# Filled stacks, shared diagonal steps of maxima, and a second batch rotated by ScalarE and GpSimd

## The chip, the cores and the metric

The kernel runs on all 8 cores of one Trainium2 chip. Each core works alone on 2 of the 16 sequences; nothing passes between cores. The metric is the device time of the slowest core in microseconds (us), the median of the runs.

## The reference

For x of shape (16, 1024, 256) in float32:

- `xn = layernorm(x)`.
- Attention on xn: `qkv = xn @ w_qkv.T + b_qkv`, 16 heads of 16 dimensions, q and k rotated (rotary embedding), scores `q.k / 4`, causal mask, softmax over the keys, times v, then `@ w_out.T + b_out`.
- A second branch on xn: `xn @ base_w.T + base_b`, plus twice a sum over 8 experts of `softmax(router) * (xn @ lora_A) @ lora_B`.
- The result is `x + attention + second branch`.

The scores have 1024 x 1024 entries a head, of which the causal half is needed, for 2 x 16 heads a core.

## The kernel before, in words

**Quads.** A core has 2 sequences (batch 0 and 1) of 16 heads. Four heads make a quad, so there are 8 quads, numbered 0 to 7; quads 0 to 3 are batch 0. For a quad two things are done with the scores, one after the other: first the row maxima of the scores are found (steps MAX), then the scores are computed again, transposed, with the maximum already subtracted, and ScalarE takes the exponential (steps E), and the values are weighted (steps PV).

**Stacks.** For each quad the rotated q and k lie in tiles `qs` and `ks` (three sets, used in turn, line L431 and L435 load them). Two heads share a tile's partitions: one in rows 0 to 63, one in rows 64 to 127 (a "half" of 64 rows). In a half, rows 0 to 47 hold three copies of 16 rows: each number is split in a high part and what is left over, and high x high, low x high, high x low are summed in one product over 48 rows (`STACK`). Rows 48 and 49 hold the row maximum (in `qs`, written by DMA from `mrow`, L459 and L464) and ones (in `ks`, L517), so steps E use 50 rows (`MROWS`). Rows 50 to 63 are not used. The matmul of the upper half and the one of the lower half are issued next to each other and fill two PSUM banks.

**MAX.** `MAXES` (L55) lists 20 steps a quad: for each block of 128 queries the keys in two parts of up to 512. Up to 256 keys wide, both pairs of heads share one step, else each has its own. `max_scores` (L692) issues the products (L707), and, where the step has the diagonal block, four masking products (L714) that add -1e30 above the diagonal: an identity of 64 rows times a mask of 64 rows, 128 columns for each pair of heads, twice, since the 128 rows of the mask are reached in two pieces of 64. The halves of both tiles that sit on other partitions are made by DMA (`other_halves`, L520, step ID). `reduce_scores` (L997, instruction L1005) takes the maxima on VectorE from both PSUM banks into `pmax`. When a quad is through, `row_max` (step RM, L1020) joins the parts, TensorE transposes (MT, L690), VectorE splits the result (MT, L1030 and L1032), and SyncE's queue writes it to row 48 of the stack (MR).

**E and PV.** 18 steps E a quad (L737, exponential L871) write to ten buffers `pt`, used in turn; GpSimd zeroes the entries above the diagonal in steps M (L1148, L1153); PV (L759) accumulates in PSUM, ScalarE copies it out (EV, L875), and SyncE's queue takes it to `oc` and the sums to `su` (H); VectorE inverts the sums (RC, L1039), and through DRAM they come back as factors `sc` (S1, S2), by which GpSimd scales (SC, L403). Then the output product follows (O, L664).

**Projections.** T transposes the normalised rows (L590), V and QK project (L622, L602), F is the second branch (L650, L651). A projection QK.b.n is rotated by four products with sine and cosine and two sums in one of three tiles `rot`; then `hi` rounds (ScalarE, L851), `lo` subtracts (L369), and both are written to DRAM. VectorE rotates straight from PSUM (L946 to L952). For n of 4 to 7 of batch 1 ScalarE first copies with the bias (QA, L846) and GpSimd multiplies in SBUF (L1164, L1165).

**Order.** Nothing is scheduled at run time. `ORDER` (L98) is a list of steps for each engine, written out by a planner and kept in the file, and `BANKS` (L154) says which of the 8 PSUM banks each step of TensorE fills. Each engine runs its list in order; a step waits on semaphores for what it reads, and for the step before in its banks.

Of the kernel before, what the change touches and what calls it, by code (L numbers as in the profile page):

```python
# [7 lines left out]
B = BATCH // CORES  # L8
# [17 lines left out]
MROWS = STACK + HL  # L26
ROWS64 = 64
PAIRS = QH // 2
# [31 lines left out]
NMAX0 = sum(1 for m in MAXES if m[0] < HBLK)  # L60
# [25 lines left out]
def steps(text):  # L86
# [109 lines left out]
def attention_ffn_block(nc, x_in, wqk_in, bqk_in, wv_in, bvb_in, br_in, base_in, wout_in, lora_in, bo_in, bb_in, angles_in, out):  # L196
# [9 lines left out]
    with ExitStack() as ctx:  # L206
# [133 lines left out]
        def fr(ap):  # L340
            return ap.bitcast(f32r)
# [74 lines left out]
        def load_stack(eng, b, g, qk, half=None):  # L416
# [4 lines left out]
            if q >= SETS:  # L421
                eng.wait_ge(*done("pe", "E", q - SETS, region_order(q - SETS)[-1]))
# [149 lines left out]
        def _(pe):  # L572
# [119 lines left out]
            def max_scores(q, m):  # L692
# [4 lines left out]
                if (q, m) == (0, 0):  # L697
                    pe.wait_ge(mask_landed, 16 * 4)
# [560 lines left out]
```

## Time and profile before

| what | value |
| --- | --- |
| median of 3 runs | 320.65 us (320.22 to 665.86) |
| profiled execution | 318.38 us |
| its span on the slowest core (core 3) | 315.5 us |
| spans of the 8 cores | 309.8 to 315.5 us |
| busy: TensorE, VectorE, ScalarE, GpSimd | 300.8, 235.6, 180.8, 117.3 us |

The span is the time from the first to the last instruction of a core. Busy is the time in which an engine has an instruction under way; matmuls are pipelined and their ends modelled, so a busy TensorE may have room. A matmul's place in the stream is better read from its start and the next one's.

### The profile page before, as it was taken

The page shows a single profiled execution, that of the slowest core. Times are in us where ns is not written, and L with a number is a line of the kernel's source. Part 1 is how long each engine was busy: PE and PEld are TensorE (multiplying, and loading weights), DVE is VectorE, ACT ScalarE, POOL GpSimd, SP SyncE. Part 2 cuts the span into 40 slices and gives each one's busy share as a digit, 9 for nine tenths or more (in the row PEclk, how much of TensorE's full clock was granted, in tenths as well). Part 3 has the DMA queues.
Part 4 walks back from the last instruction along what each step waited for, and adds up shares of the span by engine and source line. Part 5 has one row for each costly group of instructions (what it writes and reads, how often), then busy time and mean ns, then how long its engine had stood idle before and what let it go on. Part 6 is the DMA issues. An engine that isn't in the chain of part 4 may idle for free.

```text
span 315.5 us, 6183 instructions; the slowest of 8 cores (309.8 to 315.5 us)
## 1 busy us (share of the span) xinstructions
PE 300.8 (95%) x2338; PEld 173.7 (55%) x2338; DVE 235.6 (75%) x315; ACT 180.8 (57%) x216; POOL 117.3 (37%) x183
## 2 busy tenths in 40 slices
PE   5999999999999999999999999998999999998995
PEld 4666586456746575545445445544754445542474
DVE  4749898797896888989987988995788798542023
ACT  2325035216464446865877796765448879898610
POOL 5314954209926089503302304503122033126600
PEclk9999999997999999999999999999999999999799
DMA  6904758681186005903851850229066011022103
GB/s 150 281 29 127 173 160 225 166 184 28 43 219 117 0 2 109 238 29 84 181 144 24 162 161 8 64 61 168 22 137 155 15 25 53 4 67 75 35 0 133
DMA packets 22656, 32.00 MB, mean 101 GB/s; under 512 B 6948, under 2 KB 12708, under 8 KB 22628
## 3 DMA queue, kind: packets, MB, share of 16 engines
q1 hardware_dynamic: 22116, 30.84, 39.7%
q10 hardware_dynamic: 512, 0.79, 1.1%
q8 instruction: 18, 0.29, 0.4%
q14 instruction: 10, 0.08, 0.1%
HBM read 18.57 MB, written 10.60 MB: 92 GB/s over the span
## 4 chain that ended last, share of the span: by engine, by line
PE 76%; DMA 7%; DVE 5%; ACT 5%; SPq 3%; issue 2%; POOL 1%; POOLq 0%; DVEq 0%; ACTq 0%
PE psum L759 18%; PE psum L707 11%; PE psum L737 10%; PE psum L602 9%; PE psum L622 5%; PE psum L650 5%; PE psum L714 4%; DVE pmax L1005 4%; ACT pt L871 4%; PE psum L664 4%; DMA su<-oev 3%; DMA sc<-rsum_dram 2%; PE psum L651 2%; PE psum L590 2%; SPq L464 1%
## 5 line engine op out<-in xcount | busy, mean ns | idle before, releaser
L1005 DVE TENSOR_REDUCE pmax<-psum 128x2 f32<-128x1024 f32 (+3 forms) x160 | 172.0, 1113 | 33.1 <-PE psum L714 20.9
L871 ACT ACTIVATE pt<-psum 128x1024 f32<-128x1024 f32 x144 | 142.3, 1029 | 63.1 <-PE psum L737 62.1
L759 PE MATMUL psum<-pt,v_aug 128*17 128x512 f32 (+3 forms) x768 | 78.3, 496 | 1.5 <-ACT pt L871 1.2
L707 PE MATMUL psum<-ks,qs 48*128 48x512 f32 (+3 forms) x384 | 69.1, 384 | 2.2 <-DVE pmax L1005 1.1
L737 PE MATMUL psum<-qs,ks 50*128 50x512 f32 (+3 forms) x384 | 67.2, 389 | 2.6 <-ACT pt L871 0.7
L1153 POOL TENSOR_SCALAR_AFFINE_SELECT pt<-pt 128x256 f32<-128x256 f32 (+1 forms) x48 | 23.0, 482 | 98.7 <-ACT pt L871 98.4
L737 PEld LDWEIGHTS psum<-qs,ks 50*128 50x128 f32 x384 | 33.2, 186 | 40.9 <-ACT pt L871 13.9
L707 PEld LDWEIGHTS psum<-ks,qs 48*128 48x128 f32 x384 | 34.4, 184 | 32.7 <-ACT pt L871 11.1
L714 PE MATMUL psum<-maskr,identr 64*128 64x128 f32 (+1 forms) x384 | 35.4, 261 | 0.0
L714 PEld LDWEIGHTS psum<-maskr,identr 64*128 64x128 f32 x384 | 33.9, 187 | 2.3
L602 PE MATMUL psum<-xnT,wqk 128*128 128x512 f32 x64 | 29.8, 600 | 0.0
L1148 POOL TENSOR_SCALAR_AFFINE_SELECT pt<-pt 128x256 f32<-128x256 f32 x64 | 24.3, 407 | 12.7 <-ACT pt L871 12.1
L759 PEld LDWEIGHTS psum<-pt,v_aug 128*17 128x17 f32 x768 | 14.7, 96 | 25.9 <-issue 19.5
L622 PE MATMUL psum<-wv,xnT 128*128 128x272 f32 x64 | 18.8, 449 | 0.0
L602 PEld LDWEIGHTS psum<-xnT,wqk 128*128 128x128 f32 x64 | 11.5, 190 | 11.3 <-issue 11.0
L650 PE MATMUL psum<-base,xnT 128*128 128x256 f32 x64 | 16.8, 386 | 0.0
L995 DVE TENSOR_TENSOR x<-psum,x 128x512 f32<-128x512 f32 x14 | 9.6, 688 | 9.6 <-PE psum L664 6.3
L369 POOL TENSOR_TENSOR rot<-rot 128x1024 f32<-128x1024 f32 x6 | 14.3, 2384 | 6.5 <-ACT rot L851 6.5
L622 PEld LDWEIGHTS psum<-wv,xnT 128*128 128x128 f32 x64 | 13.7, 222 | 3.7 <-ACT pt L871 0.4
L822 ACT ACTIVATE xnT<-psum 128x512 f32<-128x512 f32 x8 | 4.6, 597 | 16.3 <-PE psum L590 16.3
L403 POOL TENSOR_TENSOR oc<-oc,sc 128x1024 f32<-128x1024 f32 x3 | 7.1, 2374 | 18.4 <-DMA sc<-rsum_dram 18.4
L650 PEld LDWEIGHTS psum<-base,xnT 128*128 128x128 f32 x64 | 11.8, 190 | 2.5 <-issue 0.5
(101 smaller groups left out, 235.0 us busy)
## 6 DMA issues: line engine op xcount, KB each, us to landing
parts_dram<-rot SPq DMA_DIRECT2D x16, 512.0 KB, 4.9
ks<-parts_dram SPq DMA_DIRECT2D x14, 256.0 KB, 5.0
qs<-parts_dram SPq DMA_DIRECT2D x14, 256.0 KB, 7.1
ks<-parts_dram SPq DMA_DIRECT2D x18, 128.0 KB, 3.5
x<-x_in_dram SPq DMA_DIRECT2D x8, 256.0 KB, 6.4
out_dram<-x SPq DMA_DIRECT2D x8, 256.0 KB, 2.2
qs<-parts_dram SPq DMA_DIRECT2D x14, 128.0 KB, 5.8
oc<-oev SPq DMA_DIRECT2D x56, 32.0 KB, 2.3
```

Source lines behind the costliest of these rows:

```text
L369: ops.tensor_tensor(rot[:, :, 0, :], rot[:, :, 0, :], rot[:, :, 1, :], ALU.subtract).then_inc(sig, 1)
L602: last = nc.tensor.matmul(bank, wqk[:, k, 2 * g + eo, :], xnT[:, k, half * HALF:(half + 1) * HALF], start=(k == 0), stop=(k == KD - 1))
L622: last = nc.tensor.matmul(bank[:, m, 0:D + NML], xnT[:, k, i * P:(i + 1) * P], wv[:, k, :], start=(k == 0), stop=(k == KD - 1))
L650: nc.tensor.matmul(dst, xnT[:, k, i * P:(i + 1) * P], base[:, k, :], start=(k == 0), stop=False)
L707: last = nc.tensor.matmul(bank[:, a, n * w:(n + 1) * w], fr(qset[rows, p, i * P:(i + 1) * P]), fr(kset[rows, p, key0:key0 + w]), start=(n ...
L714: last = nc.tensor.matmul(dst, fr(identr[rows, n, :]), fr(maskr[rows, n, :]).unsqueeze(1).broadcast_to([ROWS64, len(pairs), P]), start=Fal ...
L737: last = nc.tensor.matmul(bank[:, a, at:at + HALF - f], fr(kset[rows, n, jj * P:(jj + 1) * P]), fr(qset[rows, n, t0 + f:t0 + HALF]), start ...
L759: last = nc.tensor.matmul(values_of(q, half)[32 * h:32 * h + VC, f:HALF], v_aug[b][:, jj, g * QH + h, :], src[:, a, at:at + HALF - f], sta ...
L871: nc.scalar.activation(pt_of(q, r)[:], bank_of("E", q, r), ACT.Exp, scale=SCORE_SCALE).then_inc(signal["act", "E"], 1)
L1005: nc.vector.tensor_reduce(pmax[:, :, pairs[0]:pairs[-1] + 1, i, c], src, AX, ALU.max).then_inc(signal["dve", "MAX"], 1)
L1148: last = nc.gpsimd.affine_select(out=ends, in_=ends, compare_op=ALU.is_ge, fill=0.0, base=0, pattern=[[0, 2], [1, P]], channel_multiplier=-1)
L1153: nc.gpsimd.affine_select(out=blocks, in_=blocks, compare_op=ALU.is_ge, fill=0.0, base=0, pattern=pattern, channel_multiplier=-1).then_inc ...
```

## The change

- `ks` and `qs` are set to zero once by GpSimd (six steps Z, one memset of 128x2048 each, placed in its list at the start). The maxima and the ones move from rows 48, 49 to rows 62, 63 of a half. MAX now multiplies 62 rows (`QROWS`), E 64.
- `MAXES` is made anew, 18 steps a quad. For each half of the queries: two steps D, each with the diagonal blocks of two query blocks and both pairs (4 products of 128 columns a bank) and one mask for all four; a step N (two products of 256 columns); two steps M (128 and 384 columns, reduced by two instructions); and for the second half eight steps F of 512 columns. `pmax` has three slots for a query block where it had two.
- The mask: the stationary side is `later`, three shifted triangles made by GpSimd, the moving side the identity, 64 columns for each of four blocks. The four DMAs of `other_halves` go.
- Batch 1 is rotated by ScalarE and GpSimd throughout: QK.1.0 to QK.1.3 leave VectorE's list.
- `ORDER` and `BANKS` are new.

Parts of the new lists against the old ones, each line one stretch of one list:

```
TensorE, before:  E.4.13 MAX.5.19 O.0.3 O.0.1 MT.0.6 O.0.2 MAX.6.0 E.4.14
TensorE, after:   E.4.15 MAX.6.0 E.4.16 MT.0.6 O.0.3 MAX.6.1 E.4.17 MAX.6.2
TensorE, before:  E.7.9 PV.7.3 E.7.10 MAX.7.5 E.7.11
TensorE, after:   E.7.8 PV.7.3 E.7.9 MAX.7.4 E.7.10
TensorE, after:   PV.0.6 E.1.1 MAX.2.10-11 PV.0.7 E.1.2
ScalarE, before:  E.7.5-7 EV.6.1 E.7.8-17
ScalarE, after:   E.7.5-6 EV.6.1 E.7.7-17
ScalarE, after:   E.0.5-7 QA.1.3 QA.1.7 GT.1.0 E.0.8 QA.1.6 E.0.9-10
GpSimd, before:   M.0.4 QK.1.7 sum.1.2 M.0.13-14
GpSimd, after:    Z.0.1 R.0.1 R.0.0 R.0.3 R.0.2 MB.0.0 Z.0.5 Z.0.4 Z.0.3 Z.0.0 Z.0.2 BJ.0.0
GpSimd, after:    M.0.4 B.1.3 QK.1.5 QK.1.3 QK.1.2 QK.1.6 B.1.2 sum.1.1 QK.1.7 M.0.13-15
SyncE, after:     MR.0.1 Wh.1.0 Wl.1.0 K.0.2
```

The core of the diff:

```diff
-MROWS = STACK + HL
 ROWS64 = 64
+QROWS = ROWS64 - HL
...
 MAXES = []
-for _i in range(BLK):
-    for _c, _key0, _w in [(0, 0, min(_i + 1, HBLK) * P)] + ([(1, HALF, (_i - HBLK + 1) * P)] if _i >= HBLK else []):
-        MAXES += [(_i, _c, _key0, _w, p) for p in ([(0, 1)] if _w <= HALF // 2 else [(0,), (1,)])]
+for _h in range(2):
+    _i0, _key0 = HBLK * _h, HALF * _h
+    MAXES += [("D", [(i, i * P, P, p, (2 * p + i - d) * P) for p in range(PAIRS) for i in (d, d + 1)]) for d in (_i0, _i0 + 2)]
+    if _h:
+        MAXES += [("F", [(i, 0, HALF, p, 0)]) for i in range(HBLK, BLK) for p in range(PAIRS)]
+    MAXES += [("N", [(_i0 + 2, _key0, 2 * P, p, 2 * P * p) for p in range(PAIRS)])]
+    MAXES += [("M", [(_i0 + 1, _key0, P, p, 0), (_i0 + 3, _key0, 3 * P, p, P)]) for p in range(PAIRS)]
...
             def max_scores(q, m):
-                i, _, key0, w, pairs = MAXES[m]
+                kind, parts = MAXES[m]
...
-                diagonal = key0 + w == (i + 1) * P
-                for n, p in enumerate(pairs):
+                for n, (i, key0, w, p, at) in enumerate(parts):
                     for a in range(2):
-                        rows = slice(ROWS64 * a, ROWS64 * a + STACK)
+                        rows = slice(ROWS64 * a, ROWS64 * a + QROWS)
...
-                if diagonal:
+                if kind == "D":
                     for n in range(2):
                         for a in range(2):
                             rows = slice(ROWS64 * a, ROWS64 * (a + 1))
-                            dst = bank[:, a, 0:len(pairs) * w].rearrange("p (n w) -> p n w", w=w)[:, :, w - P:w]
-                            last = nc.tensor.matmul(dst, fr(identr[rows, n, :]), fr(maskr[rows, n, :]).unsqueeze(1).broadcast_to([ROWS64, len(pairs), P]),
-                                                    start=False, stop=(n == 1), skip_group_check=True)
+                            dst = bank[:, a, :].rearrange("p (n w) -> p n w", w=P)[:, :, n * ROWS64:(n + 1) * ROWS64]
+                            last = nc.tensor.matmul(dst, fr(later[rows, (n - a) % 3, :]), fr(identr[rows, a * ROWS64:(a + 1) * ROWS64]).unsqueeze(1).broadcast_to([ROWS64, len(parts), ROWS64]),
+                                                    start=False, stop=True, skip_group_check=True)
...
+            def clear_stack(n):
+                if n // 2 == SETS - 1:
+                    for table in range(4):
+                        pool.wait_ge(*done("pe", "CS", 0, table))
+                nc.gpsimd.memset((qs, ks)[n % 2][n // 2][:], 0.0).then_inc(signal["pool", "Z"], 1)
```

## Rows read from the trace of the kernel before

**Rows 1.** The page: shares of the span in the chain that ended last.
```profile
PE 76%; DMA 7%; DVE 5%; ACT 5%; SPq 3%; issue 2%; POOL 1%; POOLq 0%; DVEq 0%; ACTq 0%
```
**Rows 2.** Stages: from:to and length, engines' busy us (instructions), TensorE clock, DMA share, GB/s.
```profile
56.44:81.71 25.27, 25.10 (x125) 14.77 (x125) 21.32 (x25) 9.49 (x15) 11.47 (x9) 0.93 0.51 122
...
115.22:218.45 103.23, 98.94 (x962) 52.36 (x955) 90.36 (x98) 74.28 (x80) 37.10 (x63) 1.00 0.46 106
218.45:284.71 66.26, 65.42 (x599) 34.97 (x599) 48.78 (x56) 48.45 (x53) 14.71 (x35) 1.00 0.27 64
```
**Rows 3.** Waits of the whole span: engine line waited for, us in total, times, longest.
```profile
DVE pmax L1005 <- PE psum L714: 20.9, 37, 2.1
PE psum L664 <- POOL oc L403: 1.3, 1, 1.3
```
**Rows 4.** TensorE in order of time: start us, us, line, shape, count (merged).
```profile
48.13 0.44 PE L707 MATMUL psum<-ks,qs 48*128 48x128 f32 x4
48.40 0.45 PE L714 MATMUL psum<-maskr,identr 64*128 64x256 f32 x4
...
50.15 0.40 PE L714 MATMUL psum<-maskr,identr 64*128 64x256 f32 x4
50.38 0.34 PE L707 MATMUL psum<-ks,qs 48*128 48x384 f32 x2
50.56 0.33 PE L714 MATMUL psum<-maskr,identr 64*128 64x128 f32 x4
50.73 0.39 PE L707 MATMUL psum<-ks,qs 48*128 48x384 f32 x2
...
269.04 0.39 PE L707 MATMUL psum<-ks,qs 48*128 48x512 f32 x2
269.27 0.34 PE L714 MATMUL psum<-maskr,identr 64*128 64x128 f32 x4
```
**Rows 5.** Groups by shape: count, busy us, mean ns, idle us before them.
```profile
L1005 DVE TENSOR_REDUCE pmax<-psum 128x2 f32<-128x1024 f32 x96 | 114.6, 1221 | 20.5 <-PE psum L707 10.8 <-PE psum L714 8.9
L1005 DVE TENSOR_REDUCE pmax<-psum 128x2 f32<-128x768 f32 x32 | 29.6, 949 | 5.6 <-PE psum L714 5.4
L1005 DVE TENSOR_REDUCE pmax<-psum 128x4 f32<-128x512 f32 x16 | 11.0, 690 | 2.9 <-PE psum L714 2.6
L946 DVE SCALAR_TENSOR_TENSOR rot<-psum,bqk,cos 128x512 f32<-128x512 f32 x6 | 4.5, 745 | 5.4 <-PE psum L602 5.4
L846 ACT ACTIVATE rot<-psum,bqk 128x512 f32<-128x512 f32 x4 | 2.8, 688 | 3.1 <-DMA parts_dram<-rot 2.7 <-PE psum L602 0.4
L1165 POOL TENSOR_TENSOR rot<-rot,sin 128x512 f32<-128x512 f32 x2 | 2.6, 1281 | 0.0
```
**Rows 6.** GpSimd and VectorE in order of time, the start: memsets and sums of rotations.
```profile
0.97 0.20 POOL L1174 MEMSET identf<- 128x128 f32 x1
...
1.36 0.30 POOL L1174 MEMSET identr<- 128x256 f32 x1
...
22.65 0.72 POOL L1127 TENSOR_TENSOR rstd<-veps,minus_half 128x2 f32<-128x2 f32 x1 [8.61 <-DVE veps L921]
...
24.12 1.62 DVE L363 TENSOR_TENSOR rot<-rot 128x1024 f32<-128x1024 f32 x1
...
37.91 2.36 POOL L363 TENSOR_TENSOR rot<-rot 128x1024 f32<-128x1024 f32 x1
38.48 2.87 DVE L363 TENSOR_TENSOR rot<-rot 128x1024 f32<-128x1024 f32 x1
```
**Rows 7.** All engines in order of time, the end of quad 6.
```profile
282.12 0.54 SPq L477 DMA_DIRECT2D su<-oev  x1
...
287.01 0.35 DVE L1039 RECIPROCAL su_inv<-su 128x32 f32<-128x32 f32 x1 [2.09 <-DMA su<-oev]
...
291.79 0.90 PE L737 MATMUL psum<-qs,ks 50*128 50x512 f32 x4 [0.65 <-DMA qs<-mrow]
```
**Rows 8.** Cores: span and mean granted TensorE clock.
```profile
core 5: 309.8 us, clock 0.998
```

More of the change, by code:

```diff
@@ L514, in ones_rows @@
                 sp.wait_ge(ones_ready, 1)
+                sp.wait_ge(*made("Z", 0, 2 * g + 1))
                 for a in range(2):
[L516 removed]
+                    row = ROWS64 * a + QROWS
                     sp.dma_start(ks[g][row:row + HL, :, :].rearrange("o p (h t) -> o (p h) t", t=HALF),
                                  ones.unsqueeze(1).broadcast_to([HL, 2 * PAIRS, HALF])).then_inc(ones_landed, 16)
[L520 to L524 removed]
             for kind, b, idx in ORDER["sp"]:
@@ L1003, in reduce_scores @@
                     dve.wait_ge(*made("RM", 0, piece_of(q - 1, 1)))
-                src = bank_of("MAX", q, m)[:, :, 0:len(pairs) * w].rearrange("p a (n w) -> p a n w", w=w)
-                nc.vector.tensor_reduce(pmax[:, :, pairs[0]:pairs[-1] + 1, i, c], src, AX, ALU.max).then_inc(signal["dve", "MAX"], 1)
+                bank = bank_of("MAX", q, m)
+                i, _, w, p, _ = parts[0]
+                if kind == "D":
+                    src = bank.rearrange("p a (k i w) -> p a k i w", k=PAIRS, w=w)
+                    last = nc.vector.tensor_reduce(pmax[:, :, :, i:i + 2, DIAG_SLOT], src, AX, ALU.max)
+                elif kind == "N":
+                    last = nc.vector.tensor_reduce(pmax[:, :, :, i, SAME_SLOT], bank.rearrange("p a (k w) -> p a k w", w=w), AX, ALU.max)
+                elif kind == "F":
+                    last = nc.vector.tensor_reduce(pmax[:, :, p, i, FULL_SLOT], bank, AX, ALU.max)
+                else:
+                    for i, _, w, p, at in parts:
+                        last = nc.vector.tensor_reduce(pmax[:, :, p, i, SAME_SLOT], bank[:, :, at:at + w], AX, ALU.max)
+                last.then_inc(signal["dve", "MAX"], 1)
             def row_max(p):
@@ L1182, in _ @@
             nc.gpsimd.affine_select(out=sel_sums[:], in_=sel_sums[:], compare_op=ALU.not_equal, fill=1.0, base=-DH, pattern=[[-32, QH]], channel_multiplier=1).then_inc(ident_ready, 1)
-            nc.gpsimd.affine_select(out=fr(identr[:, 0, :]), in_=identr[:, 0, :], compare_op=ALU.not_equal, fill=1.0, base=0, pattern=[[-1, P]], channel_multiplier=1)
-            nc.gpsimd.affine_select(out=fr(maskr[:, 0, :]), in_=maskr[:, 0, :], compare_op=ALU.is_ge, fill=MASKED, base=0, pattern=[[-1, P]],
-                                    channel_multiplier=1).then_inc(mask_ready, 1)
+            nc.gpsimd.affine_select(out=fr(identr[:]), in_=identr[:], compare_op=ALU.not_equal, fill=1.0, base=0, pattern=[[-1, P]], channel_multiplier=1)
+            for n in range(3):
+                last = nc.gpsimd.affine_select(out=fr(later[:, n, :]), in_=later[:, n, :], compare_op=ALU.is_ge, fill=MASKED, base=(0, -ROWS64, ROWS64)[n], pattern=[[1, P]],
+                                               channel_multiplier=-1)
+            last.then_inc(mask_ready, 1)
             for kind, b, idx in ORDER["pool"]:
```

134 lines of the change are left out of this document (65 added, 69 removed).

## The prediction

> **What bounds the kernel now.** I read the page first: by the table above TensorE is busy for 300.8 of 315.5 us, and it carries 76% of the chain [rows 1], but its ends are modelled, so this alone does not say that it is full. The table of stages tells more. From 115.22 to 218.45 four quads pass, 25.8 us each (the joins RM of quads 1 and 5 are the ends). VectorE is busy 90.36 of 103.23 us there, 88%, ScalarE 74.28, or 72%; from 218.45 to 284.71 it is VectorE 48.78 and ScalarE 48.45 of 66.26, about 73% each [rows 2]. So no engine alone sets the time of the middle: three lists run against each other through four pairs of PSUM banks, and VectorE, the fullest, still waits 20.9 us in all for a masked step of TensorE, which is itself held by banks and by exponentials [rows 3]. Before this, from 56.44 to 81.71, VectorE has 21.32 us of work in 25.27 with ScalarE at 9.49; there the rotations of batch 1 stand between the maxima, and the granted clock of the stretch is 0.93, that is, about 3.5 us at 1.2 GHz and the rest at 2.4 [rows 2]. A saving on TensorE therefore counts where it leads, and a saving on VectorE where it is in front.
>
> **The sum, TensorE.** Times here go from one start to the next, for two matmuls side by side (both halves of 64 rows). A product of 512 columns takes 0.23 (269.04 to 269.27), of 384 0.18 (50.38 to 50.56), of 256 0.12 (half of 50.15 to 50.38). Two masks of 128 columns take 0.17 (50.56 to 50.73), two of 256 take 0.23 [rows 4]. The masks of a quad were eight pairs of the first and four of the second: 8 x 0.17 + 4 x 0.23 = 2.3 us; now four of the second, 0.9. Saved: 1.4 a quad, 11 in all. The products were 12 of 512, 4 of 384, 4 of 256, 4 of 128 columns; now 8, 4, 4 and 20. Columns stay the same, but a product of 128 costs more a column, since a weight load goes with each. Its price is not seen in a row of four, as a step D issues them. Below: 0.085 (half of the two masks). Above: 0.135 (half of 48.13 to 48.40, with the first load in the open) [rows 4]. I take 0.11, the middle, as in a step D only the first load lies open. Then the products rise by 16 x 0.11 - 4 x 0.23 = 0.84 a quad, 6.7 in all (0.44 to 1.24 a quad by the ends). TensorE saves 0.55 a quad, 4.4 us; by the ends 7.7 or 1.3. That 62 and 64 rows are multiplied where there were 48 and 50 I cost at nothing: masks of 64 rows took 0.45 ns a column (0.23 for 2 x 256), products of 48 rows 0.45 too (0.23 for 512).
>
> **VectorE.** A maximum over 1024 entries takes 1.22, over 768 0.95, over 512 0.69 [rows 5]. A quad had 14, 4 and 2 of these: 22.3 us. Now it has 14 of the first, and four steps M of 768 plus 256. The small one is not shown; 0.43 continues the line (0.26 for each 256), 0.26 and 0.69 are its ends. 14 x 1.22 + 4 x 1.38 = 22.6: 0.3 more a quad, 2.7 in all; the join RM over three slots adds 0.07 each by the same line, 0.7. Against it four rotations leave, 8 instructions of 0.745 [rows 5]: 6.0 less, all of it between 56.44 and 81.71. ScalarE gets four copies of 0.69 = 2.8 in a stage where it has 15 us of room, and GpSimd eight products of 1.28 = 10.2 [rows 2, 5]. GpSimd's memsets took 0.20 and 0.30 for 128 and 256 entries [rows 6]; with 0.10 for each 128 more, 2048 entries cost 1.7, six of them 10. The first stands ahead of R.0.1, the others fill a stretch up to 22.65 us in which GpSimd waited 8.61 us for VectorE's statistics [rows 6]; up to 1.5 us of the five may come late, and R.1.1 and the biases behind them wait for that.
>
> **What reaches the end.** (1) 56.44 to 81.71: VectorE loses 5.7 net, but TensorE's projections stay and become what is late next; I count half, -3, with 0 and -6 as ends. (2) In the four middle quads TensorE saves 0.55 while VectorE, 88% full, gets 0.37 more: +1 us for the four, between -2 (TensorE leads) and +1.5. (3) In the other four quads TensorE's 0.55 counts: -2. (4) The output product of batch 0 waited 1.3 us for GpSimd's factor [rows 3]; its first step now stands behind E.4.16 instead of E.4.13, and the factor's own chain is as early as it was: -1.3. What is late next is VectorE. (5) At the end the last maxima rows waited for the sums: su went out at 282.12, VectorE's inverse came at 287.01 after 2.09 idle, and E.7.0 at 291.79 after another wait [rows 7]. The copy EV.6.1 now comes ahead of E.7.7: one exponential earlier, -0.7. (6) The four DMAs of `other_halves` stood on SyncE's queue ahead of the first load of `ks`; TensorE had other work until 47.8, so 0. The sum is -3 + 1 - 2 - 1.3 - 0.7 = -6.0 against the profiled execution's 318.38 (span 315.5), so 312.4. The median of the runs, 320.65, is 2.3 above that execution; carried over, I predict **314.6 us**, 1.9% less.
>
> **A rule weighed.** VectorE's sum of rotations took 2.87 us at 38.48, when GpSimd's had run since 37.91, and 1.62 at 24.12 [rows 6]: 2.87 is 1.79 up to the end of GpSimd's at 40.27, and 1.08. The Trainium skill, "SBUF — State Buffer", section Who interferes with whom, says that a VectorE instruction with two SBUF inputs and a GpSimd one that reads SBUF exclude each other, while one that only writes does not hinder it. By the first half the trace agrees, with its 1.79 us of waiting. By this rule the new memsets cost VectorE nothing, as in the sum above; were they to block as a read does, the sum would be about 3 us worse, as two sums in the start could each wait for one memset of 1.7. The maxima read PSUM and are not touched by it.
>
> **The rivals.** *A: the idle time goes.* VectorE idles 12.9 us in the four middle quads, and core 5, whose clock hardly fell (0.998), ends at 309.8 [rows 2, 8]. If the new lists take half of that idle time over eight quads less uneven steps, say -5, on top of -6, the time is 309.6. For it: all but four steps a quad now have the same 1024 entries. Against: each list still waits for the two others at every step. *B: VectorE leads.* If the four middle quads and those after follow VectorE, (2) is +1.5, (3) 0, and (1) -1 since TensorE's projections are in front; with (4) and (5) that is -1.5, so 319.1. For it: 88%. Against: the chain gives VectorE 5% [rows 1]. *C: slower, ScalarE's queue is held.* With all of batch 1 rotated through ScalarE, QA.1.7 and QA.1.6 stand among the exponentials of quad 0 and wait until a `rot` tile's writes to DRAM have landed; such a wait was 2.7 us for one [rows 5]. Behind them are all further exponentials, then PV, then TensorE. The writes wait on SyncE's list behind MR.0.1: four issues and two more of 0.54, and a landing as long as that of su, up to 4.9 [rows 7], 8.1 in all. GpSimd's part of the loop grows as well: between M.0.4 and M.0.13 it has five rotations of 2.56 and a sum of 2.5, 15.3 us and more, where one rotation and a sum, 4.9, stood [rows 5, 6]. It decides from the point where the two holds together exceed 12 us; two of 8.1 give -6 + 16.2 = +10.2, so 330.9. For it: three tiles `rot` for the whole loop. Against: M.0.13 is needed only at PV.0.7, which stands behind E.1.1, fifteen steps E after E.0.4, 21 us at 25.8 / 18 each. *D: the padding does not do nothing.* If 62 to 64 rows changed a product's price by a tenth either way, that is a tenth of the 5.2 us of products MAX a quad (8 x 0.23 + 4 x 0.18 + 4 x 0.12 + 20 x 0.11) and about as much of E, 8 us over eight quads; the equal 0.45 ns speaks against it, and I give it no case of its own.
>
> **How the numbers follow.** Forecast (gain of 2 to 9 us) 0.55; A 0.18; B 0.17; C 0.10. A measurement of this kernel tells a change from none at about 2%, 6.4 us: below 314.2 is faster, above 327.1 slower. Of the forecast's 0.55 the end below 314.2 gets 0.24, of B nothing; of C's 0.10 0.07 lies above 327.1. So faster 0.42, same 0.51, slower 0.07. The range reaches from A, with the low price of a 128-column product (3.3 less), to B, with the dear one (3.1 more): 306.5 to 322.
>
> **What would show it.** Masks: 128 matmuls of 256 columns, starts 0.12 apart. Products of 128 columns in a step D: starts 0.11 apart; at 0.06 the saving is larger, at 0.2 it is gone. VectorE: 176 maxima, about 233 us busy. The stretch from the first RM to the second shortens from 25.3 to about 22. The wait of the output product for GpSimd is gone. Wrong would be: the middle quads at 25 or less (A), at 26.5 with VectorE over 90% busy (B), or a wait of ScalarE's copy for a DMA of several us near 75 to 100 us (C).

## The result, and the profile after

The changed kernel takes 322.8 us (median of 18 runs, 320.4 to 325.8) where the kernel before takes 320.4 in the same session: a ratio of 1.0069, interval 1.0039 to 1.0098. The forecast was 314.6, with a range of 306.5 to 322. The kernel is 0.7% slower, within 2% of no change, and outside my range. The profiled execution took 323.0 us, its slowest core 321.3. In some executions the cores of one die show a lower granted clock and take longer; ratios, and clocks averaged over runs, leave these out.

The table of stages of the changed kernel, between the same joins RM as [rows 2] (the first column is from:to and length, then busy us of each engine with instructions in brackets, TensorE's clock, DMA share, GB/s):

```profile
57.68:75.27 17.59, 16.67 (x93) 9.45 (x93) 16.59 (x20) 8.04 (x14) 7.38 (x6) 1.00 0.26 70
75.27:107.97 32.70, 32.70 (x215) 19.73 (x215) 26.83 (x34) 16.88 (x24) 27.36 (x26) 1.00 0.40 98
107.97:219.38 111.41, 106.86 (x1002) 53.27 (x1000) 92.03 (x108) 80.82 (x86) 40.65 (x67) 1.00 0.49 107
219.38:286.91 67.53, 63.72 (x559) 33.05 (x557) 49.15 (x59) 46.20 (x51) 16.72 (x35) 0.95 0.23 53
286.91:321.30 34.39, 27.53 (x186) 15.52 (x185) 6.67 (x14) 13.81 (x17) 10.49 (x16) 0.87 0.17 57
```

First to second RM fell from 25.27 us [rows 2] to 17.59, more than I had hoped; but TensorE has 93 matmuls in it where it had 125, as projections have moved into the next quad. The four middle quads grew from 103.23 to 111.41. Part of that is no loss: the new order packs more of the exponentials' and values' work between the same maxima (1002 matmuls instead of 962, ScalarE 80.82 us instead of 74.28), so stages marked by RM no longer hold the same work. The last two stages show an actual loss: a clock of 0.95 and 0.87, and 34.39 us from the last RM to the end, where 30.8 were before (315.5 less 284.71, [rows 2]). By the mean over the eight cores the last stage takes 32.9 us and took 30.0.

TensorE's waits in the changed kernel (engine, line, what it waited for: us in total, times, longest), against [rows 3]:

```profile
PE psum L663 <- POOL oc L407: 2.4, 1, 2.4
PE psum L757 <- POOL pt L1162: 1.9, 1, 1.9
...
PE psum L589 <- DVE xn L925: 1.3, 1, 1.3
...
PE psum L735 <- DMA qs<-mrow: 0.8, 1, 0.8
```

The wait for the output product's factor, whose end I had booked as 1.3 gained, is there and has grown to 2.4. A wait for GpSimd's masks near the end (line L1162) is new, as is one for VectorE's normalisation. SyncE's queue shows where the first comes from (start us, us to issue, line, what):

```profile
203.50 0.97 SPq L437 DMA_DIRECT2D ks<-parts_dram  x2
204.57 0.84 SPq L441 DMA_DIRECT2D ks<-parts_dram  x2
205.52 0.83 SPq L437 DMA_DIRECT2D qs<-parts_dram  x2
206.46 0.82 SPq L441 DMA_DIRECT2D qs<-parts_dram  x2
207.73 0.38 SPq L492 DMA_DIRECT2D rsum_dram<-su_inv  x1
214.64 1.19 SPq L504 DMA_DIRECT2D sc<-rsum_dram  x2
```

The eight stack loads K.1.2 now stand ahead of S1.3.0, the store of the reciprocals `rsum_dram`. That store is issued behind them, and its data, as I read it, go behind theirs: from its issue to the issue of the load that waits for it, 6.9 us pass; in the kernel before 2.1. And GpSimd near the end:

```profile
293.98 0.64 POOL L1162 TENSOR_SCALAR_AFFINE_SELECT pt<-pt 128x512 f32<-128x512 f32 x1
296.53 2.34 POOL L418 TENSOR_TENSOR oc<-oc,sc 64x1024 f32<-64x1024 f32 x1 [1.92 <-DMA sc<-rsum_dram]
298.82 0.76 POOL L1162 TENSOR_SCALAR_AFFINE_SELECT pt<-pt 128x256 f32<-128x256 f32 x2
```

The scaling SC.1.1 (L418) stands ahead of the masks M.7.0 and M.7.1, waits 1.92 us for a DMA, runs 2.34, and only then do the masks come for which PV.7.0 waits. Behind both waits the granted clock fell to 1.2 GHz (columns as in the table of stages; 0.5 is 1.2 GHz):

```profile
222.00:228.00 6.00, 5.45 (x36) 3.93 (x36) 1.83 (x3) 0.74 (x1) 2.20 (x6) 0.72 0.03 8
...
300.00:306.00 6.00, 6.00 (x26) 2.29 (x22) 0.65 (x1) 0.59 (x1) 1.66 (x5) 0.54 0.01 3
```

In the page's row of 40 slices (tenths of full speed, a slice is 8 us) these are the 8 of 225 to 233 us and the 5 of 297 to 305. The 7 of 249 to 257 is a third fall; the waits ahead of it are 0.6 us and less.

```profile
PEclk9999889999999999999999999999899799999598
```

The two 8s of 32 to 48 us come up below.

Last, the start: VectorE's normalisations N.0.3 and N.0.2, and GpSimd with the new memsets at the same time:

```profile
12.41 0.74 DVE L925 TENSOR_SCALAR xn<-x,mv,rstd 128x256 f32<-128x256 f32 x2
13.48 7.39 DVE L925 TENSOR_SCALAR xn<-x,mv,rstd 128x256 f32<-128x256 f32 x2 [0.33 <-PE psum L589]
```
```profile
13.55 1.80 POOL L1180 MEMSET ks<- 128x2048 f32 x1
15.30 1.80 POOL L1180 MEMSET qs<- 128x2048 f32 x1
17.04 1.80 POOL L1180 MEMSET ks<- 128x2048 f32 x1
18.79 3.84 POOL L1180 MEMSET qs<- 128x2048 f32 x2
```

A pair of normalisations takes 0.74 us alone and 7.39 while memsets run; on the eight cores of this execution the second pair takes 3.2 to 3.9 us on five and 6.8 to 7.4 on three. I had said that memsets cost VectorE nothing.

The experiments ran on other chips, where the kernel before takes 318 to 320 us; each is told as a ratio to it. The changed kernel itself was run there too. Where a few tenths count I use the mean over the eight cores, of their spans or of a stage, as the slowest core varies more.

### The profile page after: what moved, and what is told of

Same layout as the page of the kernel before. It is cut to its first block, busy times and chain, and to the rows that moved or that the text cites. A ratio compares the mean times of both kernels' runs of the same rounds, so it can differ in the third digit from the quotient of the medians.

```text
span 321.3 us, 6088 instructions; the slowest of 8 cores (314.2 to 321.3 us)
## 1 busy us (share of the span) xinstructions
PE 300.0 (93%) x2274; PEld 167.3 (52%) x2274; DVE 237.2 (74%) x323; ACT 183.3 (57%) x220; POOL 139.0 (43%) x201
## 4 chain that ended last, share of the span: by engine, by line
PE 70%; DMA 8%; SPq 6%; DVE 5%; ACT 4%; issue 3%; POOL 2%; DVEq 0%; ACTq 0%; POOLq 0%
PE psum L757 17%; PE psum L705 12%; PE psum L735 10%; PE psum L601 8%; PE psum L649 5%; PE psum L621 4%; PE psum L663 4%; DMA sc<-rsum_dram 3%; ACT pt L869 2%; SPq L486 2%; PE psum L650 2%; DMA rsum_dram<-su_inv 2%; PE psum L712 2%; DMA x<-x_in_dram 2%; DVE xn L925 1%
## 5 line engine op out<-in xcount | busy, mean ns | idle before, releaser
L1010 DVE TENSOR_REDUCE pmax<-psum 128x2 f32<-128x1024 f32 x64 | 76.3, 1221 | 13.8 <-PE psum L705 13.7
L705 PE MATMUL psum<-ks,qs 62*128 62x128 f32 (+3 forms) x576 | 71.6, 331 | 2.3 <-ACT pt L869 0.9
L735 PE MATMUL psum<-qs,ks 64*128 64x512 f32 (+3 forms) x384 | 65.6, 385 | 3.8 <-ACT pt L869 1.7
L1162 POOL TENSOR_SCALAR_AFFINE_SELECT pt<-pt 128x256 f32<-128x256 f32 (+1 forms) x48 | 23.1, 484 | 96.5 <-ACT pt L869 96.0
L705 PEld LDWEIGHTS psum<-ks,qs 62*128 62x128 f32 x576 | 45.6, 190 | 32.6 <-issue 11.5
L735 PEld LDWEIGHTS psum<-qs,ks 64*128 64x128 f32 x384 | 33.5, 187 | 46.7 <-ACT pt L869 21.1
L1006 DVE TENSOR_REDUCE pmax<-psum 128x8 f32<-128x1024 f32 x32 | 38.6, 1221 | 14.7 <-PE psum L712 14.2
L1013 DVE TENSOR_REDUCE pmax<-psum 128x2 f32<-128x256 f32 x64 | 40.2, 684 | 7.4 <-PE psum L705 7.4
L757 PEld LDWEIGHTS psum<-pt,v_aug 128*17 128x17 f32 x768 | 15.0, 96 | 26.5 <-issue 19.0
L1008 DVE TENSOR_REDUCE pmax<-psum 128x4 f32<-128x1024 f32 x16 | 19.5, 1221 | 4.6 <-PE psum L705 4.6
L712 PE MATMUL psum<-identr,later 64*128 64x256 f32 x128 | 15.1, 314 | 0.0
L663 PE MATMUL psum<-wout,oc 128*128 128x256 f32 x48 | 12.6, 409 | 2.4 <-POOL oc L407 2.4
```

What stands on the lines that cost most here:

```text
L663: last = nc.tensor.matmul(bank[:, n * D:(n + 1) * D], oc[:, k, i * P:(i + 1) * P], wout[:, k, :], start=(k == 0), stop=(k == KD - 1))
L705: last = nc.tensor.matmul(bank[:, a, at:at + w], fr(qset[rows, p, i * P:(i + 1) * P]), fr(kset[rows, p, key0:key0 + w]), start=(n == 0), s ...
L735: last = nc.tensor.matmul(bank[:, a, at:at + HALF - f], fr(kset[rows, n, jj * P:(jj + 1) * P]), fr(qset[rows, n, t0 + f:t0 + HALF]), start ...
L757: last = nc.tensor.matmul(values_of(q, half)[32 * h:32 * h + VC, f:HALF], v_aug[b][:, jj, g * QH + h, :], src[:, a, at:at + HALF - f], sta ...
L1006: last = nc.vector.tensor_reduce(pmax[:, :, :, i:i + 2, DIAG_SLOT], src, AX, ALU.max)
L1010: last = nc.vector.tensor_reduce(pmax[:, :, p, i, FULL_SLOT], bank, AX, ALU.max)
```

## The experiments

**The four late list items.** Theory L: the loss sits in four items of the new lists. Edit:

```diff
-H.3.0 MR.0.5 S2.2.0 H.3.1 K.1.2 S1.3.0 S2.3.0 MR.0.6 K.1.3 H.4.1 H.4.0
+MR.0.5 H.3.0 S2.2.0 H.3.1 S1.3.0 S2.3.0 K.1.2 MR.0.6 K.1.3 H.4.0 H.4.1
...
-SC.1.0 M.7.13-17 SC.1.1 M.7.0-4
+SC.1.0 M.7.13-17 M.7.0-1 SC.1.1 M.7.2-4
```

> Theory L (the late lists ate the gain): in the changed kernel four items stand in an order that makes TensorE wait: the loads K.1.2 (eight DMAs) ahead of the reciprocal rows S1.3.0 on SyncE, MR.0.5 behind H.3.0, H.4.1 ahead of H.4.0, and on GpSimd SC.1.1 ahead of the masks M.7.0-1. In its trace the waits are 2.4 us at 219.88 with 1.2 GHz behind it, 1.0 at 196.52, 0.8 at 247, and 1.9 at 297.60 with 1.2 GHz behind it. With these four put back as they were in the kernel before, L expects some 2.4 + 1 + 0.8 + 1.9 us of waits and 2 to 4 us of low clock back: 314 to 317 us, and no 0.5 of granted clock near 220 and 300. Theory M (the memsets hold VectorE in the start, masks cost 0.17 instead of 0.12) expects the same gaps to be filled by what is late next: 320 to 323.

Measured: 314.0 us, ratio 0.9869 (0.9801 to 0.9937); once more on another chip:

> The changed kernel with the four list items put back, once more, as control on the same chip. Expected: ratio 0.985 to 0.99, mean granted clock over the cores 0.99.

0.9910 (0.9887 to 0.9933). The control, the changed kernel unedited:

> The changed kernel itself, once more on the chip of the experiments, as their control. In its profiled execution the granted clock was 0.81 for 6 to 15 us in the start on all cores; the kernel with four list items put back has the same start and shows no 0.81, and its first RM comes at 54.0 instead of 57.68. If the lists alone make the gain (theory L), the changed kernel is at 322 to 323 here too, the 0.81 stretch is either there again or the loss is at the other end. If the 0.81 stretch is a matter of the execution and not of the code, it is gone here, the first RM comes near 54, and the time is 318.5 to 320.5: then of the 9 us between the two kernels only 5 belong to the lists.

320.7 us, ratio 1.0045 (0.9992 to 1.0098). By the ratios the four items are worth 4 to 6 us, and with them put back the changed kernel is the faster one. The means of the cores' spans in the profiled executions say the same: 313.8 with the items as changed, 308.7 and 309.0 without. The control also shows that the clock of 0.81 is gone. In the changed kernel's first profile all eight cores had it for 6 to 15 us in the start; here are 6 us of its slowest core, and the same of the control:

```profile
30.00:36.00 6.00, 6.00 (x18) 3.44 (x17) 4.54 (x14) 3.24 (x7) 0.00 (x0) 0.81 0.63 186
```
```profile
30.00:36.00 6.00, 6.00 (x20) 3.03 (x19) 5.18 (x15) 2.41 (x5) 0.00 (x0) 1.00 0.60 140
```

So the code alone does not bring it. In the first session the mean clocks of all eighteen executions of the changed kernel are 0.972 to 0.978, those of the control, where they count, 0.983 to 0.986, so it may be a matter of that chip; but the kernel before did not show it in its own profile, so the code may have a part. The Trainium skill, "TensorE: Matmul & The Clock Gate", Part 1, tells of a peak-current limit that takes a whole die to 13/16 of the full clock. The 0.81 of the row agrees with that level; what set it off here, and ended it, is open. By the mean over the cores the first RM comes 3.0 us later in the first profile than in the control's.

**One item at a time.** Only K.1.2 moved back; only M.7.0-1 moved back:

> The changed kernel with one item moved: the loads K.1.2 go behind S2.3.0 on SyncE's list, as in the kernel before. Theory L: the output product's wait at 219.88 (2.4 us) and the 0.5 of clock behind it go, 2.5 to 4 us less than the changed kernel on this chip. If instead the stretch from 189 to 219 is set by VectorE or by banks (29.6 and 29.8 us in the kernel with all four items back as well), the gain is under 1 us.

> The changed kernel with one item moved: GpSimd makes the masks M.7.0-1 before it scales SC.1.1, as in the kernel before. Theory L: the wait of PV.7.0 at 297.60 (1.9 us) and the low clock behind it go: the stretch from the last RM to the end, 34.4 us in the changed kernel and 30.8 before, is 30 to 31, and the time 3.5 to 4.5 less than the changed kernel on this chip. Rival: the tail is a matter of the late H.4.0 and of the order of the last exponentials; then it stays above 33.

Measured, on the control's chip: 318.6 us, 1.0004 (0.9961 to 1.0047), and 316.5, 0.9935 (0.9888 to 0.9983), against 320.7. Two and four us; the first alone is within the intervals, but its mean span falls too, by 2.6 (311.2 against 313.8), and the second by 3.3 (310.5). Two stages tell them apart, in means over the cores:

| kernel | middle quads' end to last RM | last RM to the end |
| --- | --- | --- |
| the changed kernel (control) | 65.5 us | 33.1 us |
| K.1.2 back | 63.5 | 33.2 |
| M.7.0-1 back | 65.5 | 29.8 |
| all four back, two chips | 63.7, 63.8 | 29.5, 30.0 |
| the kernel before | 65.7 | 30.0 |

The loads are worth 2.0 us in the one stage, the masks 3.3 in the other, and neither touches the other's. That is all of the 5 us, so of MR.0.5 and H.4.0 no gain is seen. The last stage of the kernel with the masks ahead, on its slowest core:

```profile
282.69:312.30 29.61, 24.76 (x185) 14.47 (x185) 6.51 (x14) 13.80 (x17) 10.60 (x16) 0.96 0.20 66
```

29.61 us, where the control's slowest core takes 34.68.

**The other direction.** The two items put into the kernel before:

```diff
-S1.3.0 S2.3.0 K.1.2 MR.0.6
+K.1.2 S1.3.0 S2.3.0 MR.0.6
...
-M.7.13-17 M.7.0-1 SC.1.1
+M.7.13-17 SC.1.1 M.7.0-1
```

> The kernel before with two of the late list items of the changed kernel: K.1.2 ahead of S1.3.0 on SyncE, and SC.1.1 ahead of M.7.0-1 on GpSimd. Theory L says that what costs 6.7 us in the changed kernel is the place of these items and not what is around them: it expects 321.5 to 325, with an output product that waits 3 to 5 us near 218 instead of 1.3 and PV.7.0 waiting near 298. If the kernel before has slack for them: 318 to 319.5.

Of its six executions the rule above leaves one: 327.9 us, 1.032 of the 317.7 of the kernel before on that chip, without an interval. The profile is of another, so I read its core 1, clock 0.974; the four cores of this die took 322.2 to 324.6 us, where those of the kernel before took 313.3 to 315.5:

```profile
PE psum L663 <- POOL oc L402: 6.6, 1, 6.6
...
PE psum L758 <- POOL pt L1152: 2.7, 1, 2.7
```

Two items, 9 us and more, with the waits where they were foretold: 6.6 us for the factor and 2.7 for the masks. The wait for the factor is longer than the 3 to 5 us foretold, and the time is above the 321.5 to 325. Nothing else of the change is needed for these two waits.

**The zero rows and the memsets.**

> The kernel before with only the padding: rows to 64 a half and six memsets. Theory M expects a loss of 1 to 4 us by the start (xn held by memsets): 321.5 to 324.5, with the 0.81 stretch of granted clock seen if memsets or zero rows cause it. Theory L expects no more than 1 us, since TensorE's projections follow other work there: 320 to 321.5. Padding as a cost of TensorE's clock expects a lower mean clock in the middle quads, 0.97 instead of 0.99, and 323 to 326.

317.4 us, 0.9986 (0.9947 to 1.0025): padding alone costs nothing. Taken out of the changed kernel:

> The changed kernel without its zero rows and without the six memsets; stacks of 48 and 50 rows as before, all the rest as changed. Theory M: the memsets held VectorE's normalisation (7.39 us each for two xn instead of about 1.6) and thereby the start; it expects xn back at about 1.6 us, VectorE busy about 231 instead of 237, the first RM at 54 to 56 instead of 57.68, and 318.5 to 321 us. If the 0.81 of granted clock between 25 and 46 us comes from the memsets or the zero rows it is gone. Theory L: the lists are untouched, so the waits at 220 and 298 stay and, if the start's gain is taken up by waits for TensorE's projections, the time stays within 1 us of the changed kernel's, 322 to 324. If more rows in a product cost clock (padding as rival), the clock means rise by 0.01 or more.

321.8 us, 1.0132 (1.0051 to 1.0212), no gain but 2 to 3 us more than the control's ratio, on another chip; and taken out where the four items are put back, on two chips:

> The changed kernel with the four list items put back and without zero rows and memsets. Padding alone made the kernel before no slower (317.4 against 318.1), but in the changed order the first RM came at 50.5 without it and at 54.2 with it, and the whole kernel was not faster for it (321.8 against 320.7), since the output product then waited 3.4 to 3.9 us instead of 2.6 and the clock was low for longer. Theory L: with the late list items gone the 3.6 us of the start reach the end: 310 to 311.5, against 314.0 with zero rows. Rival (the start's gain is given back to DMAs that do not move with it, or to VectorE): 313 to 315.

> The same without zero rows and memsets, once more, on the same chip. So far the mean granted clock over the cores was 0.984 without zero rows and 0.991 with them, 0.972 and 0.984 with the changed kernel's own lists, 0.991 and 0.996 in the kernel before and in it with zero rows. If zero rows keep the clock up it is again lower by 0.005 or more here than in its neighbour with zero rows, with 0.5 near 134 and 247 us on some cores; if those differences were the chip's, the two are equal and this kernel is 2 to 3 us faster than its neighbour, by its earlier first RM.

0.9903 (0.9852 to 0.9953), and 0.9965 (0.9928 to 1.0002) beside the 0.9910 with zero rows on the same chip. My 3.6 us of an earlier first RM was wrong: I had compared one core with another. With the same code the first RM comes at 50.5 us on one core and at 54.3 on another. The means over eight cores are 52.7 to 53.9 in the kernels with memsets (without the first profile, with its 0.81, and the one without masks, 54.0) and 52.4 to 52.9 in those without memsets, so the memsets cost the start about 1 us. Against that stands a gain which I had not looked for, a higher clock (below). The memsets can also be had out of VectorE's way, the first two behind N.0.2 and the other four behind R.1.1:

> The changed kernel with the four list items put back, and its six memsets later: none ahead of VectorE's last normalisation N.0.2, two right behind it, four behind R.1.1, where GpSimd waits 10 us for a bias (the load of the ones rows of ON.0.0 moves behind K.0.1 on SyncE's list, as it waits for a memset). The zero rows stay. If the memsets held VectorE's xn (3.90 us for two, 0.74 for a pair beside no memset, and 1.28 for veps beside the first) and nothing else, the first RM is at 50.5 to 51 as without zero rows, against 54.0. If in addition the zero rows keep the granted clock up, the mean clock is 0.99 and the time 309.5 to 311.5, ratio to before 0.975 to 0.98. Rival (the start's gain is given back later, as in the kernel without zero rows): ratio 0.985 to 0.99.

VectorE's pair takes 0.73 us again:

```profile
13.41 0.73 DVE L925 TENSOR_SCALAR xn<-x,mv,rstd 128x256 f32<-128x256 f32 x2 [0.61 <-PE psum L589]
```

Ratio 0.9821 (0.9783 to 0.9860) against 0.9910 on the same chip; but run again in the last batch it gave 0.9880; the mean first RM is 53.4 against 53.5, and the mean spans of the two profiles are 308.2 and 309.0, those of the kernel with early memsets 308.7 and 309.0. So no gain is shown, 1 us at most, and the first RM at 50.5 was not met. VectorE's delay was mostly hidden: of the 7.39 us on the first profile's slowest core 1.3 reached TensorE as a wait.

**The steps and the rotation, in the old order.**

> The kernel before with the padding and the 18 new steps of maxima in the old order (two of twenty steps dropped from each quad, all else in its place); rotations of batch 1 still on VectorE. By my sum TensorE saves 0.55 us a quad, by the changed kernel's trace with masks at 0.17 instead of 0.12 about 0.3: Theory L expects 317 to 320 (steps gain, start loses a little). Theory M expects the dearer masks and the memsets to cancel the gain: 321 to 324, middle quads 26 us or more.

325.1 us, 1.0247 (1.0172 to 1.0323), against 317.4 with the padding alone: 18 new steps in the place of 20 old ones cost 7.6 us there. In its profile TensorE's waits for VectorE's maxima add up to 7.6 us, none over 0.8, where they were 2.8 with the padding alone; the four middle quads took 108.1 us with TensorE busy for 99.06, in the kernel before 103.2 with 98.94. So the busy time that the new steps were to save is not saved there. The order was not made anew for them; another order of these steps was not tried.

> The kernel before with the rotation of batch 1 moved to ScalarE and GpSimd alone (QK.1.0 to QK.1.3, in the places of ScalarE's and GpSimd's lists that the changed kernel gives them). My step (1) says that VectorE loses 6.0 us between the first and the second RM, and the changed kernel's stretch fell from 25.3 to 17.6. Theory R (the rotation makes the whole gain, the new steps cost): 311 to 314, first to second RM about 19. Rival (TensorE's projections and the exponentials are late next): 316 to 318.

320.0 us, 1.0059 (1.0024 to 1.0095). First to second RM is 27.5 us and not 19. TensorE was busy for 25.10 of the 25.27 us of this stage before [rows 2], and is for 25.38 now, at a clock of 0.88 instead of 0.93; so VectorE's saving had nothing to shorten. On top, ScalarE's copies free a PSUM bank later than VectorE did, TensorE waits for it, and VectorE for TensorE:

```profile
PE psum L722 <- ACT rot L861: 1.7, 1, 1.7
```
```profile
DVE pmax L1020 <- PE psum L722: 8.0, 4, 3.7
DVE pmax L1020 <- PE psum L729: 3.7, 5, 1.5
```

> All parts of the change but the new orders: zero rows, 18 new steps, rotation on ScalarE and GpSimd, in the order of the kernel before (two of twenty steps dropped from each quad). The parts alone gave 317.4 (zero rows), 325.1 (with the steps) and 320.0 (rotation) on this chip, before 318.3. If the parts add, 326 to 328; if the rotation relieves VectorE, which the steps load by 0.3 us a quad, 321 to 324. Either way what is between it and the 314.0 of the kernel with its four items put back is what the new orders give.

328.2 us, 1.0291 (1.0190 to 1.0392). The parts add (2.5% and 0.6%); the relief for VectorE does nothing in the old order. In the new order it does:

> The changed kernel with the four list items put back, and the rotation of QK.1.0 to QK.1.3 put back on VectorE, right behind the maxima ahead of which TensorE projects them. Moved alone in the kernel before, the rotation gained nothing (320.0 against 318.3). If the move is worth something only in the new order, where the projections 1.2 and 1.3 stand in the next quad, this kernel is 2 to 5 us slower than 314.0: 316 to 319, and the first to the second RM takes 20.5 instead of 17.6. If the rotation is worth nothing at all, 313 to 315.

317.9 us, 0.9987 (0.9931 to 1.0043), against 0.9869 and 0.9910 with the rotation moved: 3 to 4 us, and first to second RM 19.8 instead of 17.6. From 1.0291 to 0.99 is what the new orders give, 12 to 14 us; without them the parts together lose.

**What TensorE's time is worth.** In the kernel with the four items put back the mask matmuls are left out:

```diff
-                if kind == "D":
-                    for n in range(2):
...
-                            last = nc.tensor.matmul(dst, fr(later[rows, (n - a) % 3, :]), ...
```

> The changed kernel with the four list items put back, in which the 128 mask matmuls are left out (the maxima of the diagonal blocks then run over later keys too). It measures what TensorE's time is worth. A step D loses two starts of 0.17 and one switch, some 0.35 us, 11 us in all over 32 steps. If TensorE leads (my steps 2 and 3 for the outer quads), 6 to 11 us of it reach the end, and the 0.05 by which I had the masks too cheap cost 1 to 1.6 us. If VectorE leads (rival B), its work is unchanged and the gain is under 3 us.

0.9814 (0.9792 to 0.9835) against 0.9910 on the same chip, 312.6 us against 315.3. A step D loses 0.29 us of TensorE's time (measured below), 9 us over 32 steps; 2.7 us of it reach the end by the medians and by the mean spans of the profiles. The middle quads with and without masks, on one core each (by the mean over cores 111.0 and 109.8):

```profile
104.26:215.23 110.97, 106.24 (x990) 52.58 (x988) 92.01 (x107) 80.72 (x86) 43.41 (x69) 1.00 0.50 107
```
```profile
106.11:215.93 109.82, 103.50 (x926) 49.14 (x924) 91.78 (x107) 80.66 (x86) 43.28 (x69) 1.00 0.50 109
```

64 matmuls fewer and 1.15 us less, where 16 steps lost 4.6. Busy for 96% of these quads, TensorE still does not lead there; that the three lists hold each other is my reading.

**The place of the eight loads.** With K.1.2 behind S1.3.0 and S2.3.0, TensorE waits 2.0 to 2.7 us for the loads themselves (slowest cores). Edit, in the kernel with the four items put back and the memsets later: S1.3.0 K.1.2 S2.3.0.

> The kernel with the four list items put back and the memsets later, in which the loads K.1.2 stand between S1.3.0 and S2.3.0 on SyncE: behind the store of the reciprocal rows, ahead of their load. In the kernel with K.1.2 behind both, the last load of K.1.2 lands 10.9 us after its issue, and TensorE waits 2.3 to 2.7 us for it at 216.9; with K.1.2 ahead of both the store landed 6.9 us after its issue and the output product waited 2.6. In the middle place the loads go out 1.3 us earlier and the store has nothing ahead of it: both waits are under 1.5 us, and the time is 1 to 2 us less than the control's. Rival: the load of the reciprocals then lands behind the 2 MB of K.1.2, and the output product waits 2 us or more: no gain or a loss.

> The kernel with the four list items put back and the memsets later, once more, as control on the same chip: ratio to before 0.978 to 0.986.

Measured: 309.5 us (309.0 to 310.1), 0.9734 (0.9703 to 0.9765), and the control 314.3, 0.9880 (0.9844 to 0.9916). SyncE, and GpSimd's scaling, in the better one:

```profile
197.70 0.38 SPq L492 DMA_DIRECT2D rsum_dram<-su_inv  x1
198.18 0.86 SPq L437 DMA_DIRECT2D ks<-parts_dram  x2
...
202.22 1.19 SPq L504 DMA_DIRECT2D sc<-rsum_dram  x2
```
```profile
211.20 2.38 POOL L407 TENSOR_TENSOR oc<-oc,sc 128x1024 f32<-128x1024 f32 x1 [0.58 <-DMA sc<-rsum_dram]
```

The small store is ahead of the big loads and its way to DRAM passes while they are issued, instead of holding the queue. Neither wait is left on any core; no wait of TensorE between 190 and 260 us is over 0.5 us. By the medians it is more than the 1 to 2 us foretold; by the mean spans it is 2.1 (306.9 against 309.0), and the stage that holds the loads takes 62.2 us instead of 63.8. It is 2.7% under the kernel before: this version beats both.

## Why the prediction was wrong

The step that failed is (4), and with it the part of the sum that should have priced the lists. I wrote that "the factor's own chain is as early as it was". It was not: on SyncE's list its store had been moved behind eight loads. I had read the new lists for TensorE and VectorE, and of SyncE's only the four DMAs of step (6). So where the sum had -1.3 the wait was 2.4 to 2.6 us; with K.1.2 put back that stage is 2.0 us shorter. GpSimd's list hid a second such step, 3.3 us. Both stand in the new `ORDER`, and the trace of the kernel before had the prices: 2.36 us for this scaling, and a median of 3.5 to 7.1 us for loads of the stacks to land.

Step by step. (1) The stage from the first to the second RM: -3 forecast, -7.7 in the profile, but b_rot and a_rotback show that the cause was not VectorE's 6 us alone. Moved alone, the rotation makes the stage longer (27.5), as TensorE filled it; in the new order it is worth 2.2 us in the stage and 3 to 4 in all, near the -3 that I booked, and the rest of the stage came from the order. (2) The middle quads: +1 forecast, +8.2 by the marks. The marks mislead, and I had used them as if the work between them stayed. My lower bound, that TensorE leads, is not borne out: without masks the four quads took 1.2 us less. (3) -2 for TensorE's saving in the other quads: by the run without masks a us of TensorE's time is worth a quarter to 0.3, so 4 x 0.55 x 0.25, an estimate of -0.5. The masks were priced a little low. Forecast 0.12 from start to start, their pairs start 0.17 apart, and the next matmul follows 0.12 behind the second pair. Shown are a step D, a second one's masks, and masks of 256 columns of the kernel before in the same place, ahead of a step E:

```profile
115.15 0.61 PE L705 MATMUL psum<-ks,qs 62*128 62x128 f32 x8
115.60 0.45 PE L712 MATMUL psum<-identr,later 64*128 64x256 f32 x4
115.95 0.50 PE L735 MATMUL psum<-qs,ks 64*128 64x384 f32 x4
```
```profile
140.53 0.45 PE L712 MATMUL psum<-identr,later 64*128 64x256 f32 x4
140.82 0.40 PE L735 MATMUL psum<-qs,ks 64*128 64x512 f32 x2
```
```profile
128.58 0.41 PE L714 MATMUL psum<-maskr,identr 64*128 64x256 f32 x4
128.82 0.40 PE L737 MATMUL psum<-qs,ks 50*128 50x512 f32 x2
```

Eight products, in four pairs side by side, take 0.45 from start to start, 0.11 a pair as forecast. Two pairs of masks take 0.35 here and 0.29 at the median of the 22 such places ahead of a step E; I had 0.23, and in the kernel before it is 0.24 in the rows above and 0.27 at the median of the 20 such places. Against the 0.23 that is 0.06 a step D, 1.9 us of TensorE's time over 32 steps, and leaves 2.5 of the 4.4 saved. The trace doesn't say whether the mask's four strided pieces or its weight load is the reason, and no run tried it. VectorE made its 176 maxima as forecast; it was busy for 237.2 us and not 233, and for 231.2 in the changed kernel without memsets. (4) -1.3 forecast; with K.1.2 as changed it was +1.1 and the clock behind it, with K.1.2 in the middle place the -1.3 is there. (5) -0.7 forecast; SC.1.1 ahead of the masks made the last stage longer, by 2.9 us in the mean over the cores. With the masks ahead it is 29.5 to 30.0, where it was 30.0, so the 0.7 is not seen. (6) 0, and TensorE waited for nothing of the kind.

With the four items put back the kernel stands 0.9 to 1.3% below the one before, 3 to 4 us; the sum had 6.0. So the sum was right in sign for the change without them, and too large by TensorE's price and a little by the masks. That it comes so near is in part luck: its terms were savings of TensorE and VectorE, and the new steps in the old order lose 7.6 us; the gain is that of new orders, 12 to 14 us, for which the sum had only -1.3 and -0.7. And 1.3 to 1.8 us of the gain lie ahead of the first RM (55.5 us before, 54.2 and 53.8 with the items put back, means over the cores at its end), where the sum had nothing; which of the changes brings them was not tried.

The rule that I weighed came from the Trainium skill, "SBUF — State Buffer", section Who interferes with whom. I had used its line on instructions with two SBUF inputs. The next lines say that a `tensor_scalar` can, if its operands meet conditions, enter a mode in which the one of VectorE and GpSimd that issues first holds the shared ports for its whole instruction and blocks the other. VectorE's normalisation is a `tensor_scalar`: 7.39 us for 0.74 agrees. It mattered little, about 1 us, as TensorE had other work. The three us by which I said the sum would be worse were too many also for this form. And the 1.79 us of waiting that I read for the sum of rotations were rather 1.65: alone such a sum takes 1.22 on VectorE in the changed kernel, not 1.08.

Of the rivals none happened. C (ScalarE's queue held by copies) came nearest in sign, but ScalarE's copies wait for no such DMA. Of A and B neither sign was met: the middle quads take 27.9 us each and not 25 or 26.5, with VectorE busy for 83%. My D said that the padding does something, priced through a product's time; a product of 512 columns at 62 rows still takes 0.23 at the least, the 0.45 ns a column, and the effect came by another way.

## What to carry to other kernels

When a change rewrites hand-made orders, compare every queue item by item, the DMA queue first, and ask of each item that has overtaken another what the overtaken one feeds; here two overtakings took back all that the change gave, 5 us against 3 to 4. A small store whose landing a later load awaits goes ahead of big loads, and its own load behind them: the landing then costs the queue nothing. And before booking a saving of one engine in a stage, look whether another is busy for all of it, as TensorE was here for 25.10 of 25.27 us. A stage between two marks can be compared only while the same work lies between them, and by the mean over the cores: one core's first RM lies up to 4 us from another's.

## What the hardware showed

With zero rows in the stacks the granted clock was higher. Mean over cores and runs, with and without: 0.996 and 0.991 (the kernel before, same chip), 0.984 and 0.972 (the changed kernel, two chips), 0.992 and 0.984 (four items put back, same chip). The profiles show where. In the kernel before, seven of eight cores fall to 1.2 GHz between 72 and 75 us, with zero rows none, and first to second RM takes 25.1 us without and 23.7 with them in the mean. The stage with them, of [rows 2]'s first line without:

```profile
56.62:80.32 23.70, 23.52 (x128) 13.83 (x128) 21.30 (x25) 9.54 (x15) 9.80 (x9) 1.00 0.55 129
```

In the new order it is near 245 us: 8, 5 and 7 of eight cores fall in the three profiles without zero rows, none to three in the eleven with them. Nine us of the slowest core with the four items put back, with zero rows and without:

```profile
243.00:252.00 9.00, 8.41 (x89) 4.69 (x85) 8.54 (x13) 7.02 (x9) 0.41 (x1) 1.00 0.10 22
```
```profile
243.00:252.00 9.00, 8.23 (x53) 4.93 (x51) 6.50 (x11) 5.39 (x6) 0.41 (x1) 0.62 0.04 11
```

At 62 and 64 rows the engine kept 2.4 GHz where at 48 and 50 it fell to 1.2 for most of the stretch; it had instructions under way for 8.41 and 8.23 us, but at the lower clock 53 matmuls instead of 89. With the four items put back, the stage from the end of the middle quads to the last RM takes 63.7 and 63.8 us with zero rows, 65.8 and 65.3 without, about 2 us, more than the 1 us of the memsets. The edit adds the rows and the memsets together, so the pairs show the two at once; with the memsets moved later the clock stays at 0.992 and 0.993, so their place is not the cause. Zero rows did not keep the clock everywhere: with all parts in the old order all eight cores fall near 73 us again. How they act is not shown.

VectorE's normalisations were held up by GpSimd's memsets beside them, and not always for one memset only: a pair of 0.74 us took 3.2 to 3.9 us, the length of two memsets, on most cores, and 6.8 to 7.4, through four of them, on three cores of one execution.
